# One decoder layer on eight cores: the three maximum units of a pair in other places of TensorE's order

**Trace summary.** The page is one execution under the profiler, slowest core; times in us unless marked ns, Lnnn a source line. Parts: engine busy times, 40 slices in busy tenths (PEclk is TensorE's granted clock), DMA queues, the critical chain, the costliest instruction groups (busy, mean ns, idle before and its releaser), DMA issues.

```text
span 211.0 us, 3844 instructions; the slowest of 8 cores (210.0 to 211.0 us)
## 1 busy us (share of the span) xinstructions
PE 203.5 (96%) x1539; PEld 127.9 (61%) x1539; DVE 141.4 (67%) x250; ACT 91.6 (43%) x108; POOL 131.0 (62%) x96
## 2 busy tenths in 40 slices
PE   6999999999999999999999999999999999999984
PEld 6866778675765566567555466565546544445762
DVE  3456957789978666317577567776753976798663
ACT  2003166124346573546385484544440728540231
POOL 5319141000016999999999999999999999520200
PEclk9999999999999999999999999999999999999999
DMA  5999999000049000000005000000000000000000
GB/s 138 281 233 286 246 358 331 20 3 0 3 129 261 11 0 0 3 3 0 0 16 188 0 0 0 3 0 0 0 3 0 0 3 0 0 0 2 3 25 25
DMA packets 3649, 13.58 MB, mean 64 GB/s; under 512 B 432, under 2 KB 944, under 8 KB 2864
## 3 DMA queue, kind: packets, MB, share of 16 engines
q1 hardware_dynamic: 3632, 13.34, 21.6%
HBM read 13.07 MB, written 0.26 MB: 63 GB/s over the span
## 4 chain that ended last, share of the span: by engine, by line
PE 91%; DVE 3%; DMA 1%; ACT 1%; issue 1%; POOL 0%; DVEq 0%
PE psum L1257 23%; PE psum L1215 9%; PE psum L1234 7%; PE psum L1246 6%; PE psum L1242 6%; PE psum L1238 6%; PE psum L1202 4%; PE psum L1297 3%; PE psum L1172 2%; PE psum L1151 2%; PE psum L1122 2%; PE psum L1367 2%; PE psum L1040 2%; PE psum L1057 2%; DMA x_in<-in_x 1%; PE psum L1266 1%
## 5 line engine op out<-in xcount | busy, mean ns | idle before, releaser
L499 POOL TENSOR_TENSOR fold_room<-fold_room 128x1024 f32<-128x1024 f32 (+1 forms) x38 | 90.4, 2378 | 6.6 <-DVE fold_room L800 2.2
L581 ACT ACTIVATE fold_room<-psum 128x1024 f32<-128x1024 f32 (+1 forms) x52 | 52.2, 1024 | 49.5 <-PE psum L1246 46.1
L1257 PE MATMUL psum<-fold_room,kv 128*64 128x512 f32 (+1 forms) x208 | 50.3, 604 | 0.0
L776 DVE TENSOR_REDUCE pmax<-psum 128x1 f32<-128x402 f32 x48 | 27.6, 576 | 21.2 <-PE psum L1215 17.1
L1215 PE MATMUL psum<-K,QU 64*128 64x402 f32 x128 | 29.2, 406 | 0.6 <-DVE pmax L776 0.5
L1215 PEld LDWEIGHTS psum<-K,QU 64*128 64x128 f32 x128 | 17.6, 184 | 16.9 <-issue 11.2
L777 DVE TENSOR_REDUCE pmax<-psum 128x1 f32<-128x402 f32 x48 | 27.2, 566 | 0.0
L1257 PEld LDWEIGHTS psum<-fold_room,kv 128*64 128x64 f32 (+1 forms) x208 | 12.7, 136 | 21.2 <-issue 18.3
L1234 PE MATMUL psum<-QU,K 64*128 64x512 f32 (+1 forms) x104 | 23.6, 413 | 0.0
L1246 PE MATMUL psum<-SH,ones_r 64*128 64x512 f32 (+1 forms) x104 | 22.4, 391 | 0.0
L1242 PE MATMUL psum<-QU,K 64*128 64x512 f32 (+1 forms) x104 | 22.3, 390 | 0.0
(11 more groups left out here) (167 smaller groups left out, 279.1 us busy)
## 6 DMA issues: line engine op xcount, KB each, us to landing
fold_room<-in_Wq SPq DMA_DIRECT2D x2, 1024.0 KB, 18.1
WoT<-in_Wo SPq DMA_DIRECT2D x1, 2048.0 KB, 25.5
fold_room<-in_kc_q SPq DMA_DIRECT2D x4, 384.0 KB, 13.9
WoT<-in_w_gate SPq DMA_DIRECT2D x1, 1024.0 KB, 7.7
WoT<-in_w_up SPq DMA_DIRECT2D x1, 1024.0 KB, 9.7
WoT<-in_w_down SPq DMA_DIRECT2D x1, 1024.0 KB, 5.8
fold_room<-in_W_qr SPq DMA_DIRECT2D x4, 192.0 KB, 11.9
kckv<-in_kc_kv SPq DMA_DIRECT2D x1, 512.0 KB, 20.7
```

The costliest lines, as they stand in the source:

```text
L499: pool.tensor_tensor(acc[g % 2][0:m, :], acc[g % 2][0:m, :], probs[0:m, slot(t), :], ALU.add).then_inc(added[g], 1)
L581: act.activation(probs[0:m, slot(t), :].rearrange("p (s n) -> p s n", s=2), psum[0:m, 2 * (t % 2):2 * (t % 2) + 2, :], ACT.Exp).then_inc(p ...
L776: dve.tensor_reduce(pmax[:, 0, blk, k:k + 1], psum[:, b0, 0:CH], AX.X, ALU.max).then_inc(free[b0], 1)
L1257: ins = pe.matmul(psum[s * DC:(s + 1) * DC, PV, :], kv[0:m, k, 0:DC], probs[0:m, slot(t), s * QC:(s + 1) * QC], start=k == 0, stop=k == NK ...
```

**Old kernel.**

| | before |
|---|---|
| time, median of 2 runs (range) | 231.38 us (231.35 to 231.4) |
| profiled execution: its own time / its span on the slowest core | 212.72 / 211.0 us |
| granted TensorE clock, all cores | 0.999 to 1.0 |
| TensorE busy | 203.5 us, 96% |
| VectorE, ScalarE, GpSimd busy | 141.4 (67%), 91.6 (43%), 131.0 us (62%) |
| chain of work that ended last | TensorE 91%, VectorE 3% |
| of it: `context` L1257, `unit` L1215, `score_tile` L1234 to L1246 | 23%, 9%, 25% (7 + 6 + 6 + 6) |
| TensorE's waits in the view of waits, 97 to 200 us | 0.6 us in two waits |
| maximum of one half unit on VectorE, L776 and L777 | 0.576 and 0.566 us |

**Computes.**

```python
x = x + self_attention(layernorm(x))                 # 16 heads, causal, 256 x 256
# latent cross attention, b = 2 halves of the 16 heads' queries, L = 1601 context rows of 64
scores = einsum('bshr,bhlr->bhsl', q_r, k_r)         # no scale, no mask
attn   = softmax(scores, axis=-1)                    # needs the maximum over l
ctx_c  = einsum('bhsl,bld->bhsd', attn, kv_rope)
x = x + einsum('bshk->bso', ctx_c @ w_kc_kv, Wo)
x = x + bitlinear(sigmoid(bitlinear(ln(x), w_gate)) * bitlinear(ln(x), w_up), w_down)   # d_ff 1024
```

**Patch.** The first unit stays ahead of the first score tile. The second moves from between the score tiles to behind the second one. The third moves from ahead of the contexts to between them: of two contexts one runs ahead of it. Every pair does the same work as before, the banks are handed out in the same order, and VectorE's, ScalarE's and GpSimd's programs are unchanged. Fifteen of the 26 pairs have a unit in the third place (one of them two units there), and in thirteen of those at least one context now stands ahead of it.

```diff
             for p in range(NPAIR):
 
-                for half in range(2):
-                    for g, u, c in UNITS.get((p, half), ()):
-                        unit(g, u, c)
-                    score_tile(2 * p + half)
-                for g, u, c in UNITS.get((p, 2), ()):
+                units = [UNITS.get((p, i), ()) for i in range(3)]
+                for g, u, c in units[0]:
+                    unit(g, u, c)
+                score_tile(2 * p)
+                score_tile(2 * p + 1)
+                for g, u, c in units[1]:
                     unit(g, u, c)
                 for item in SIDE.get(p, ()):
...
-                for t in CONTEXTS.get(p, ()):
+                tiles = CONTEXTS.get(p, ())
+                for t in tiles[:len(tiles) // 2]:
+                    context(t)
+                for g, u, c in units[2]:
+                    unit(g, u, c)
+                for t in tiles[len(tiles) // 2:]:
                     context(t)
```

**After the run.** New time over old: 1.0207, so slower.

| | before | after |
|---|---|---|
| time, median of the undisturbed executions | 212.68 us | 217.11 us |
| ratio, 95% interval | | 1.0207 [1.0192, 1.0222] |
| span of core 0 | 210.2 us | 214.8 us |
| TensorE's waits for VectorE in the loop, core 0 | 0.5 us | 2.4 us |
| VectorE, ScalarE, GpSimd busy (slowest core) | 141.4, 91.6, 131.0 us | 141.5, 91.8, 130.7 us |

The change makes the kernel 2.1% slower, 4.4 us; the interval reaches from 1.9 to 2.2%, so it is slower for certain, but whether by more than 2% stays open.

A forecast was written before the change was run, and what follows sets the result against it. TensorE was taken to bound the kernel, so all added time arrives at the end: 7.0 us for thirteen pairs, with small waits gained and lost, made 231.38 + 7.2 = 238.6 us, range 236.0 to 240.6 us in eight of ten.

The forecast's parts named there:

- What bounds the loop: Loop, 97 to 200 us: TensorE bounds it, waits only 0.6 us and carries 91% of the chain that ended last.
- the price of one more block of contexts: Pairs with a unit between the contexts: two round trips between array shapes, not one; 0.54 us more, thirteen pairs, 7.0 us.
- the three terms of the 0.54 us: Each added round trip: 0.27 us out of the half-row shape, then 0.17 + 0.10 us for the step back.
- The step out of the half-row shape: From half-row units to all-row contexts: 0.27 us, from unit starts 0.46 us ahead of a context, 0.19 between score tiles.
- The rival with a second step of only 0.2 us: Lone unit's weights load under the context ahead, neighbours share the drain: 13 x 0.2 = 2.6 us, 234.0 us; within 2%: 0.15.
- Nothing else in the pair gets shorter: Pairs with parted contexts: the second unit only trades the place that the third had, so nothing offsets the 0.54 us.
- The waits: Pairs 0 and 7, two last units together: waits for banks, some 0.4 us each by the 0.57 us of one maximum.
- The pair with four units: There a context now parts the units, so it loses about 0.8 us of a wait for banks.
- two pairs without a third unit: The other two pairs with units but none in third place: each pays under 0.1 us.

**Why the prediction was right in its direction and wrong in its size.**

A pair is one turn of the loop: two score tiles, up to three short units (two half-row matmuls each, whose maxima VectorE takes for the next group) and the contexts of two tiles, which use all rows. The change moves, in TensorE's order, the second unit behind both score tiles and the third between the two contexts. It made the kernel 2.07% slower (4.4 us on 212.7). The forecast was slower, by 7.2 us, 3.1%: the direction was right, the size was not.

The loss has two causes. In three of the 26 pairs, 0, 7 and 18, which lost 2.6 us, TensorE newly waits for VectorE's maxima (1.7 us of idle time). In the other pairs the second block of contexts costs more than the moved second unit gives back, 1.8 us in all.

**What bounds the loop: right.** TensorE was said to wait for nothing there, so that whatever it does longer arrives at the end. Core 0's span grew by 4.6 us, its loop of 26 pairs by 4.44 us, and the busy times of the other engines stayed. Before the change TensorE waited for VectorE for 0.5 us in the whole loop.

**The step that failed: the price of one more block of contexts.** It was put at 0.54 us a pair, in 13 pairs 7.0 us. Measured: with the third unit put between the contexts and the second left in its place, an ordinary pair takes 4.92 us where it took 4.65, 0.27 us more, and it costs the same 0.27 us with a score tile between the contexts in place of the unit. Of the three terms of the 0.54 us, 0.17 for a block of contexts beyond its matmuls held (four matmuls take 1.01 us, their share of a longer block is 0.85), and so did 0.10 for a unit behind a context (0.29 us to the score tile). The step out of the half-row shape, 0.27 us, is what failed: with it the unit between the contexts should have taken 0.29 + 0.27 = 0.56 us and takes 0.38, and the unit ahead of the first context should have stayed at 0.46 and takes 0.29. The error was in reading a unit's cost from the distance to the next start. Before the change a unit between score tiles was followed in 0.19 us and the last unit, ahead of the contexts, in 0.46, and the difference was taken for the step out of the half-row shape. But the last unit also paid for those ahead of it. Weight loads and matmuls of the kernel before, timeline of core 0:

```profile
108.03 0.42 PEld L1215 LDWEIGHTS psum<-K,QU 64*128 64x128 f32 x2
108.26 0.46 PE L1215 MATMUL psum<-K,QU 64*128 64x402 f32 x2
108.27 0.29 PEld L1234 LDWEIGHTS psum<-QU,K 64*128 64x128 f32 x2
108.44 0.50 PE L1234 MATMUL psum<-QU,K 64*128 64x512 f32 x2
...
109.13 0.50 PEld L1215 LDWEIGHTS psum<-K,QU 64*128 64x128 f32 x2
109.36 0.54 PE L1215 MATMUL psum<-K,QU 64*128 64x402 f32 x2
109.83 1.94 PE L1257 MATMUL psum<-fold_room,kv 128*64 128x512 f32 x8
```

and of the changed kernel, where only score tiles lie between the first and the second unit:

```profile
111.80 0.20 PEld L1215 LDWEIGHTS psum<-K,QU 64*128 64x128 f32 x2
112.03 0.36 PE L1215 MATMUL psum<-K,QU 64*128 64x402 f32 x2
112.32 0.20 PEld L1257 LDWEIGHTS psum<-fold_room,kv 128*64 128x64 f32 x4 [0.31 <-issue]
112.32 1.08 PE L1257 MATMUL psum<-fold_room,kv 128*64 128x512 f32 x4
...
113.33 0.19 PEld L1215 LDWEIGHTS psum<-K,QU 64*128 64x128 f32 x2 [0.81 <-issue]
113.33 0.46 PE L1215 MATMUL psum<-K,QU 64*128 64x402 f32 x2
```

Before, loads and matmuls grow longer with each unit among score tiles (a load 0.19, 0.29, 0.50 us; a unit 0.46, 0.54; a score round 0.40, then 0.50) while their starts keep the same distance: a delay is carried on, and comes out ahead of the contexts. The starts bear this out: in the kernel before, the last score round leads to the contexts in 0.43 us where a second unit stands ahead of its tile and no third behind it (84.63 to 85.06 us), and in 0.32 us where the pair has no unit (182.64 to 182.96). In the changed kernel loads and units stay at 0.20 and 0.36, and the unit leads to the contexts in 0.29 us. Taken by stretches, the half-row work of a pair is 109.83 - 107.05 = 2.78 us before (the pair's first unit starts at 107.05) and (112.32 - 109.90) + (113.71 - 113.33) = 2.80 us after; only the contexts grow, from 1.87 us in one block to 1.01 + 1.01 us in two. That is the 0.17 us by which an ordinary pair grew.

**The rival with a second step of only 0.2 us: near in size, not in its mechanism.** It gave 2.6 us in all and supposed that the weights of the lone unit are loaded under the context ahead of it. The measured 0.27 us a pair lies closer to 0.2 than to 0.54, but the lone unit's load starts at 113.33 us, together with its matmul and not under the context.

**"Nothing else in the pair gets shorter": wrong.** The second unit at the end of the half-row stretch, not inside it, gives back 0.10 us a pair, the difference between 4.92 us (contexts parted alone) and 4.82 us (both). Pairs 5 and 12, where it is nearly all that changed, became 0.13 and 0.12 us shorter.

**The waits: seen, but too small, and one missed.** For pairs 0 and 7, in which two units now stand together, 0.4 us each was forecast from the length of one maximum; they cost 0.93 and 0.90. Two units want four PSUM banks and there are three, so the fourth half waits 0.59 us for VectorE. With the second unit alone moved, so that it meets the third in every pair that has one, ordinary pairs have the same gap and take 5.49 us for 4.65. With pairs 0, 7 and 18 alone put back in the old order core 0's span fell by 2.5 us and the three took their old times again. Pair 18 was not thought of: its last unit has one context fewer between itself and the transposes that need its maximum, and TensorE idles 0.53 us of the 0.79 us that the pair lost. The pair with four units was to win 0.8 us and lost 0.20: TensorE had stood idle there for only 0.25 us, and since its last two units still stand side by side, the gap grew to 0.47.

**The sum.** Forecast: 7.0 us for thirteen parted pairs, 0.8 for pairs 0 and 7, 0.2 for two pairs without a third unit, less 0.8 for the pair with four. Measured: 2.0 us for twelve parted pairs (pair 18 apart), -0.25 for the two without a third unit, and 2.6 for pairs 0, 7 and 18, together 4.4 us. The block's price was twice too high and the waits were taken too small; the two errors partly cancel, so that the sum stands at six tenths of the forecast by luck and not by a right account of either part.

**What makes the block dear.** Where TensorE goes from one kind of work to the other, a weight load starts together with its matmul: the contexts' first load (both at 112.32 us) and that of the unit behind them (both at 113.33). Inside the half-row stretch a load starts about 0.23 us ahead (111.80 and 112.03). The kernel before also has a block of two contexts that is followed by matmuls of the contexts' own shape, L1280, and not by score tiles. Core 0, loads and matmuls:

```profile
182.64 0.40 PE L1246 MATMUL psum<-SH,ones_r 64*128 64x512 f32 x2
182.96 1.94 PE L1257 MATMUL psum<-fold_room,kv 128*64 128x512 f32 x8
184.83 0.18 PEld L1234 LDWEIGHTS psum<-QU,K 64*128 64x128 f32 x2 [0.81 <-ACT fold_room L581]
184.83 0.50 PE L1234 MATMUL psum<-QU,K 64*128 64x512 f32 x2
...
186.88 1.94 PE L1257 MATMUL psum<-fold_room,kv 128*64 128x512 f32 x8
188.22 0.14 PEld L1280 LDWEIGHTS psum<-fold_room,ones 65*64 65x64 f32 x2 [0.28 <-ACT fold_room L581]
188.64 0.60 PE L1280 MATMUL psum<-fold_room,ones 65*64 65x256 f32 x4
```

Ahead of a score tile the block takes 184.83 - 182.96 = 1.87 us; ahead of its own shape 1.76 us, and there the next load starts 0.42 us before its matmul. Ahead of the shift's transposes, which use all rows but 128 columns, it takes 1.87 us again (85.06 to 86.93 us). So in these rows about 0.11 us of the 0.16 that a block costs beyond its matmuls goes with the step to another shape, and that shape need not be of half rows.

The Trainium skill, page "TensorE: Matmul & The Clock Gate", section "The mechanism" of its part on row and column tiling, says that a weight load is pulled ahead of matmuls in flight if its row group doesn't conflict or if it goes to the background weight buffer. By that rule a load of all rows behind half-row matmuls may have to wait, and the rows at 112.32 us agree. That this is all of the 0.27 us was not tried: no run changed the shape and nothing else.

**What to carry to other kernels.**

Price a short operation by the length of a whole stretch with it and without it, between two points where the queue has run empty; the distance to the next start hides what is carried on, and the operation at the stretch's end shows the sum of all. Keep matmuls of one array shape together: here a second block of contexts costs 0.27 us, with a unit or a score tile between. Before moving producers in a full engine's order, go through the irregular turns of the loop (the first, those with a missing or an additional tile, those whose last result is needed at once), for three of 26 pairs made 59% of the loss.

**What the runs showed of the hardware.**

In the kernel with only the second unit moved, core 0 met two idle gaps, 0.59 and 0.26 us, shortly after each other in the pair with four units, and the granted clock fell behind them. Its windows (us, busy time of each engine, then granted clock, DMA share, GB/s):

```profile
139.00:141.00 2.00, 1.11 (x4) 0.49 (x3) 1.81 (x4) 2.00 (x2) 2.00 (x1) 1.00 0.00 0
141.00:143.00 2.00, 2.00 (x7) 0.64 (x9) 1.37 (x3) 0.63 (x1) 1.86 (x2) 0.75 0.03 8
143.00:145.00 2.00, 2.00 (x8) 0.83 (x6) 0.18 (x2) 0.00 (x0) 0.84 (x1) 0.50 0.00 0
```

TensorE was busy for 1.11 of the 2 us from 139 to 141, and then half the clock (1.2 of 2.4 GHz) was granted from 143 to 145 us, with the contexts' block at 2.98 us for 1.94. Core 1 met gaps of 0.59 and 0.25 us in the same pair and ran it at a clock of 1.00 in 6.98 us, core 0 in 8.44: nearly the same gaps cost the clock on one core and not on its neighbour. What made the difference is open.
